# Mixture 1: expert outputs in four places of the accumulator, gating steps over nine chunks, weighings at other chunks

**Trace summary.** How to read it: one execution, slowest core, us unless ns; L and a number is a source line. 1 busy time by engine, 2 the same in 40 slices (tenths; PEclk the granted TensorE clock), 3 DMA queues, 4 the chain that set the end, 5 groups by cost and what they waited for, 6 DMA issues and landing times.

```text
span 138.8 us, 3208 instructions; the slowest of 8 cores (136.6 to 138.8 us)
## 1 busy us (share of the span) xinstructions
PE 119.6 (86%) x1151; PEld 84.1 (61%) x1151; DVE 90.8 (65%) x274; ACT 68.7 (50%) x190; POOL 74.9 (54%) x107
## 2 busy tenths in 40 slices
PE   6089999999999689999995999999995989779930
PEld 1067644687556578878762768755771448669920
DVE  0035786774562895586867795567858868997673
ACT  3012424373443867978733838254682424557710
POOL 8201780309999878567699999000002331548633
PEclk9999999999999999999999999999999599999998
DMA  3999999999999998000000000000000000000001
GB/s 77 184 313 310 324 277 261 260 251 183 165 172 222 276 315 308 17 5 0 0 5 0 2 5 0 0 2 5 0 0 0 5 0 0 0 0 0 7 0 38
DMA packets 3343, 13.85 MB, mean 100 GB/s; under 512 B 504, under 2 KB 896, under 8 KB 2432
## 3 DMA queue, kind: packets, MB, share of 16 engines
q1 hardware_dynamic: 1744, 8.16, 18.6%
q0 software_dynamic: 1008, 3.67, 15.9%
q10 hardware_dynamic: 576, 1.81, 4.4%
HBM read 17.19 MB, written 0.13 MB: 125 GB/s over the span
## 4 chain that ended last, share of the span: by engine, by line
PE 62%; DVE 18%; DMA 5%; issue 5%; ACT 4%; POOL 3%; POOLq 1%; DVEq 0%; ACTq 0%
PE bank_a L369 10%; DMA head<-in_head 5%; PE bank_a L470 4%; PE bank_b L484 4%; PE bank_x L362 4%; PE bank_b L470 4%; PE bank_c L359 3%; PE bank_a L359 3%; PE bank_x L364 3%; PE bank_x L363 3%; PE bank_x L359 2%; PE bank_a L396 2%; POOL h L1154 2%; PE bank_x L369 2%; DVE ys L966 2%
## 5 line engine op out<-in xcount | busy, mean ns | idle before, releaser
L1139 POOL TENSOR_TENSOR wmix<-wmix 128x512 f16<-128x512 f32 x28 | 31.6, 1164 | 9.7 <-DMA wmix<-in_wmix 9.7
L1154 POOL TENSOR_TENSOR h<-h 128x256 f16<-128x256 f32 x40 | 26.8, 692 | 17.1 <-ACT h L771 10.1
L369 PE MATMUL bank_a<-idle 128*128 128x512 f16 x95 | 31.1, 415 | 1.2 <-DVE idle L1113 1.2
L362 PE MATMUL bank_x<-wmix,h 128*128 128x128 f16 x96 | 18.4, 219 | 3.3 <-POOL h L1154 1.9
L364 PE MATMUL bank_x<-wmix,h 128*128 128x128 f16 x96 | 18.4, 219 | 0.0
L363 PE MATMUL bank_x<-wmix,h 128*128 128x128 f16 x96 | 18.4, 219 | 0.0
L1148 POOL TENSOR_TENSOR rstd<-ve,half 128x1 f32<-128x1 f32 x8 | 4.6, 571 | 24.2 <-DVE ve L804 24.1
L369 PEld LDWEIGHTS bank_a<-idle 128*128 128x128 f16 x95 | 10.1, 113 | 8.0 <-issue 3.0
L362 PEld LDWEIGHTS bank_x<-wmix,h 128*128 128x128 f16 x96 | 9.3, 97 | 7.2 <-issue 4.3
L666 ACT ACTIVATE probs<-probs 128x512 f32<-128x512 f32 x12 | 7.2, 626 | 6.6 <-DVE probs L890 6.6
L747 ACT ACTIVATE h<-bank_b,head 128x256 f16<-128x256 f32 x16 | 7.6, 476 | 4.4 <-PE bank_b L364 3.9
(11 more groups left out here) (214 smaller groups left out, 290.7 us busy)
## 6 DMA issues: line engine op xcount, KB each, us to landing
wmix<-in_wmix SPq DMA_DIRECT2D x7, 1024.0 KB, 17.2
wmix<-in_wmix POOLq DMA_DIRECT2D x7, 512.0 KB, 23.6
watt<-in_watt ACTq DMA_DIRECT2D x1, 900.0 KB, 16.9
watt<-in_watt ACTq DMA_DIRECT2D x1, 584.0 KB, 11.2
head<-in_head SPq DMA_DIRECT2D x1, 287.5 KB, 6.7
watt<-in_watt ACTq DMA_DIRECT2D x1, 256.0 KB, 6.9
watt<-in_watt SPq DMA_DIRECT2D x1, 256.0 KB, 9.7
cs<-in_ctx SPq DMA_DIRECT2D x1, 128.0 KB, 6.7
```

What stands on the lines that cost most here:

```text
L362: mm(out, left(0), right(0), start=first, stop=False, skip_group_check=check)
L369: mm(banks[x][i][:], idle[:, 0:P], idle[:], start=True, stop=True)
L1139: g.tensor_tensor(wmix[:, 1, at], wmix32[:, at], wmix[:, 0, at], ALU.subtract).then_inc(*wmix_lo.done(n))
L1154: g.tensor_tensor(h16[:, n % HIDDEN, 1], h32[:, n % HIDDEN], h16[:, n % HIDDEN, 0], ALU.subtract).then_inc(*lo_by_pool.done(c))
```

**Starting point.**

| | before |
|---|---|
| time, median of 3 runs | 140.69 us (140.53 to 140.89) |
| time of the profiled execution | 140.86 us |
| its span on the slowest core (core 4) | 138.8 us |
| spans of the 8 cores | 136.6 to 138.8 us |
| PE, DVE, ACT, POOL busy over the span | 86%, 65%, 50%, 54% |
| mixture 1, first up matmul to end of the last weighing (core 4) | 114.61 to 134.52 us |
| granted TensorE clock, 114.5 to 134.5 us | 1.00 |

**Task.**

```python
logits = x @ router_w.T
routing_weights, selected = sparsemixer_eval(logits, 0.01)   # two maxima, two masked softmaxes, T x 2
dense_w[tok, selected] += routing_weights                    # T x 8
for e in range(8):
    h = silu(x @ w_gate[e].T) * (x @ w_up[e].T)
    out = out + dense_w[:, e:e + 1] * (h @ w_down[e].T)
x = layernorm(x + out)
```

**Modification.** Expert outputs of mixture 1 get four places: the two of before and two in the upper halves of the `c` banks; TensorE then waits for the weighing of expert e - 4. Mixture 0 keeps its two places. The gating pieces, called at chunks 0, 1, 3 and 4 before (3, 1, 3 and the remaining 3), are called at chunks 0 to 3 and 5 to 8 (1, 1, 1, 1, 1, 2, 2, and what remains). ScalarE's tanh for the gating goes from chunk 3 to chunk 4. The weighings of experts 0, 1 and 2, at chunks 5, 7 and 9 before, are at 9, 9 and 10; those of experts 3 to 7 stay at 11, 13, 15, 17 and 19.

```diff
+Y_RING = (2, 4)
...
-        def y_bank(e):
-            return banks["x"][e % 2][:, 0:TOKENS]
+        def y_bank(f, e):
+
+            n = e % Y_RING[f]
+            return banks["x"][n][:, 0:TOKENS] if n < 2 else banks["c"][n - 2][:, TOKENS:2 * TOKENS]
...
-                        if c % inner == 0 and e >= 2:
-                            pe.wait_ge(*y_read.after((f, e - 2)))
+                        if c % inner == 0 and e >= Y_RING[f]:
+                            pe.wait_ge(*y_read.after((f, e - Y_RING[f])))
...
-                    if n == 3:
+                    if n == 4:
                         act.wait_ge(*gate_link.after(12))
                         go(gw[:, 2:4], gw[:, 0:2], ACT.Tanh, scale=0.5).then_inc(gate_tanh, 1)
...
-                    for _ in range({0: 3, 1: 1, 3: 3, 4: 9}.get(n, 0)):
+                    for _ in range({0: 1, 1: 1, 2: 1, 3: 1, 5: 1, 6: 2, 7: 2, 8: 2}.get(n, 0)):
                         next(gating, None)
-                    if n >= LAG and (n - LAG) % inner == inner - 1:
-                        weigh(1, (n - LAG) // inner)
+                    for e in {9: (0, 1), 10: (2,), 11: (3,), 13: (4,), 15: (5,), 17: (6,), 19: (7,)}.get(n, ()):
+                        weigh(1, e)
```

More of the change, by code:

```diff
@@ L610, in mixture @@
                         for i in range(TILES):
-                            last = prod3(y_bank(e)[:, i * P:(i + 1) * P], lambda h: h16[:, c % HIDDEN, h, i * P:(i + 1) * P], lambda h: wmix[:, h, at:at + D],
+                            last = prod3(y_bank(f, e)[:, i * P:(i + 1) * P], lambda h: h16[:, c % HIDDEN, h, i * P:(i + 1) * P], lambda h: wmix[:, h, at:at + D],
                                          first=c % inner == 0 and i == 0, last=c % inner == inner - 1, check=True)
@@ L965, in weigh @@
                     dst = at_bank("c", i, 2 * P) if f == 0 and e == E - 1 else ys[:, i]
-                    last = stt(dst, y_bank(e)[:, i * P:(i + 1) * P], gates[:, f, i, e:e + 1], src[:, i], ALU.mult, ALU.add)
+                    last = stt(dst, y_bank(f, e)[:, i * P:(i + 1) * P], gates[:, f, i, e:e + 1], src[:, i], ALU.mult, ALU.add)
                 last.then_inc(*y_read.done((f, e)))
```

**Effect.** Faster: a run takes 0.65% less time than it did.

| | before | changed |
|---|---|---|
| median time | 141.01 us (140.14 to 143.44, 20 runs) | 140.11 us (138.99 to 149.48, 20 runs) |
| ratio | | 0.9935, 95% interval 0.9912 to 0.9958 |
| time of the profiled execution | 140.86 us | 139.51 us |
| its span on the slowest core | 138.8 us (core 4) | 137.5 us (core 6) |
| score copy to end of last weighing, all 8 cores | 19.99 to 20.02 us | 18.94 to 18.98 us |

The changed kernel is faster by 0.65%, about 0.9 us of 141. The 141.01 us are the median of 20 executions of before; the 140.69 us known at first were that of 3.

What follows compares the result with a forecast made beforehand. VectorE's gating bounds mixture 1's first half, TensorE the second. At most 2.3 us gained, less 0.4 us for held and late VectorE work, net 1.9 us: 140.69 becomes 138.8 us, 8 in 10 between 138.0 and 139.9.

Steps and rivals of the forecast that it cites:

- wait of 0.92 us for the first weighing: First half of mixture 1: TensorE waits at 124.03 us until expert 0 is weighed; the change was to remove this.
- both waits it named: First half of mixture 1: TensorE waits for a multiplication at 118.69 us and a weighing at 124.03 us; both go.
- The ceiling of 2.3 us: Mixture 1 to the last up product: TensorE could end at 128.8 us against 131.14 us, at most 2.3 us gained.
- The 14.2 us: TensorE's work in mixture 1 up to the last up product: 16 times 0.66 and 11 times 0.33 us.
- The 0.4 us taken off for VectorE being held and late: Mixture 1: 0.4 us deducted for gating steps held beside GpSimd and some down products waiting at chunks 6 to 11.
- The burst of weighings: Chunks 6 to 11: weighings of experts 0 to 3 behind the last gating pieces load VectorE; within the 0.4 us.
- its way to the other side: About eleven two-input gating steps held 0.3 us each; 3 us eat the gain, about 141.3 us; no separate chance given.
- The tail moves up unchanged: Behind the last up product: silu through last down products, weighing and norm keep their length and move up with it.

**Why the prediction was right in direction and missed in size.**

The main cause of the measured outcome: the change lets VectorE free TensorE's places earlier (the multiplication of chunk 1 comes 2.5 us after the copy of the gate scores in place of 3.7 us), and takes away TensorE's wait of 0.92 us for the first weighing; that brings 1.05 us in mixture 1, 20.01 to 18.96 us from the copy of the gate scores to the last weighing. It brings no more because six of VectorE's gating steps are held until GpSimd's subtractions beside them end, by 2.2 us in all. With one input of those steps moved to PSUM the stretch was 17.86 us, 1.10 us shorter. Holds are not new with the change: with the same inputs moved to PSUM in the kernel before, its stretch fell by 1.34 us, to 18.67 us. So of the 2.15 us between the kernel before and the changed kernel without holds, 1.34 us come from taking the holds out of the kernel before, and the change adds 0.81 us to that; the change alone leaves 1.10 us of holds in place.

- *Direction, and what bounds the kernel there.* The prediction said that TensorE is the limit only in the second half of mixture 1 and that VectorE's gating holds it back in the first. Right: both waits it named are gone from the changed trace, and the kernel is faster, ratio 0.9935 (0.9912 to 0.9958). A third wait in that half, 0.46 us at 119.98 us for GpSimd's rest, it didn't name; waits of that kind are what is left, shorter (0.17 to 0.21 us).
- *The ceiling of 2.3 us*, from TensorE's work up to its last up product (14.2 us). The 14.2 us were right: with an input in PSUM TensorE started its last up matmul 14.08 us after its first, without a wait, and one takes 0.11 us. The 2.3 us were 0.17 us too many, as the 131.14 us they start from hold the printed tail of the last up matmul; by starts, as 14.2 us is counted, it is done at 130.97 us (its start of 130.86 us and 0.11 us). That leaves 2.16 us, and the stretch without holds was shorter by 2.15 us.
- *The 0.4 us taken off for VectorE being held and late.* This is the step that failed. The mechanism was named, steps with both inputs in SBUF held until GpSimd's operation ends, but its term was mis-sized: what the changed kernel falls short of the ceiling by, and regains without holds, is 1.10 us and not 0.4 us. The burst of weighings, which the prediction put into the same 0.4 us, adds nothing when nothing is held (with the same weighings and an input in PSUM, TensorE had no wait up to its last up product); with the holds there, weighings at chunks 9, 10, 11 and 12 made the stretch 0.26 us shorter (18.70 us). Six steps were held by 0.2 to 0.5 us each. Before, four were: in the lump of gating after chunk 0 GpSimd had one subtraction to do and then stood idle for 1.43 us, while the next steps went through unheld. Dealing the steps out keeps GpSimd fed and exposes more of them (2.2 us held in place of 1.5), though what reaches the end is less (1.10 in place of 1.34 us). The 0.3 us each that the prediction gave only to its way to the other side was near the 0.37 us measured (2.2 us over six steps), and belonged in the sum, for six steps in place of its eleven. VectorE was not late at the last chunk by all of it: against the run without holds its multiplication was 1.9 us late at chunk 9 and 1.0 us at chunk 15, since without holds it caught up and then waited for silus (0.28 us at chunk 13, 0.56 us at chunk 15).
- *The wait of 0.92 us for the first weighing, counted as won.* Only in company: with four places alone the stretch shortened by 0.22 us, since the late multiplications stood right behind that wait; TensorE waited 0.41 us for the rest of a chunk instead.
- *The tail moves up unchanged.* Missed by 0.19 us: from the last up product to the last weighing it took 3.85 us against 3.66 us. The late chunks left GpSimd four subtractions in a row at the end (129.34 to 131.90 us), and TensorE's last down products waited for them. Without holds the tail was 3.66 us again.
- *The range*, 138.0 to 139.9 us, missed 140.11 us. Part of that is not mixture 1: the kernel before had a median of 141.01 us in the long comparison and 140.69 us at first, 0.3 us that a range around a difference of 2 us has to hold as well. From 140.69 us the measured 0.9 us would have led to 139.8 us, just inside the range; the gain itself was half of the 1.9 us predicted.

The Trainium skill has the rule, in "SBUF — State Buffer", section "Who interferes with whom": a VectorE instruction with two SBUF inputs gets its second one over the read interface that it shares with GpSimd and contends with a GpSimd instruction that reads SBUF, for a pair of ports that only one of them can hold at a time, while one with at most one SBUF input (outside the modes that use both ports for one tensor) does not contend. The traces agree: a 128x16 `tensor_tensor` took 0.57 us beside GpSimd's subtraction and 0.17 us without it, and 0.16 to 0.20 us beside it with one input in PSUM. The multiplications (0.40 to 0.43 us each) and weighings (0.33 to 0.35 us each), with one tensor input in PSUM, showed no hold on any core of any run.

What stays open: how the 2.2 us of held steps become 1.10 us was not taken apart step by step beyond the two chunks above, nor why the holds of before, 1.5 us, cost 1.34 us. That GpSimd's operation causes the hold rests on the coinciding ends, on the step that grew from 0.17 to 0.63 us when a subtraction was moved onto it, and on the PSUM runs; a run with GpSimd's work taken away was not made.

**What to carry to other kernels.**

When small steps of one engine are dealt out behind a pipeline, price them as they run beside the neighbours that the pipeline keeps busy: here a step of 0.17 us became one of 0.54 us on average, and the count of such steps belongs in the sum. A ceiling worked out from the limiting engine's work takes away every delay of the others, also those that the change leaves alone: of 2.15 us, 1.34 us were holds that the kernel before had already, and the change kept most of that cost. A hold of this kind hides in durations, so compare the longest and the shortest of the same instruction before trusting its mean; placing one of its two inputs in PSUM took it away. And a wait that ends last is worth only what lies between it and the next late thing: a wait of 0.92 us gave 0.22 us when removed alone.

**What the runs showed of the hardware.**

- VectorE's two-input steps on 128x16 and 128x32 f32 with both inputs in SBUF took 0.40 to 0.64 us when GpSimd was inside its 128x256 f32 subtraction (0.67 us) at their start, and ended within 0.06 us of it. One that began 0.1 us or less before a subtraction did, or up to 0.1 us before it ended, kept 0.16 to 0.18 us. `scalar_tensor_tensor` behaves as `tensor_tensor` (0.63 against 0.17 us). `tensor_reduce`, and `tensor_scalar` on 128x32, kept 0.16 to 0.18 us beside it.
- An input in PSUM costs such a small step nothing to speak of: 0.16 to 0.20 us against 0.17 us.
- Making a neighbour earlier can cost time: with ScalarE's rounding moved ahead of a tanh the stretch grew by 0.40 us, as GpSimd's subtraction then fell on a gating step.
